# Two-layer recommender on one core: the stage between the row stream and the dense products rebuilt

## The chip, the cores and the metric

One core of a Trainium2 chip runs the whole program. The metric is the device time of one execution in microseconds; the kernel before was timed in three runs and its median is 742.17 us.

## The reference

For each of 2048 samples the reference looks up an item row and a user row of 128 values and 100 history rows of the user table, scores each history row by its dot product with the user row and sums the rows by score. The three vectors side by side (384 values) go through two dense layers, each with a batch normalisation over the samples and the activation "dice" over the features, and a last dot product:

```python
scores = jnp.einsum('bhd,bd->bh', hist_emb, user_emb)
user_his_emb = jnp.einsum('bh,bhd->bd', scores, hist_emb)
x = jnp.concatenate([items_emb, user_his_emb, user_emb], axis=1)
x = _dice(_batchnorm(x @ W1 + b1, g1, be1), a1)      # 384 -> 1024
x = _dice(_batchnorm(x @ W2 + b2, g2, be2), a2)      # 1024 -> 512
return x @ W3 + b3

def _batchnorm(x, gamma, beta):
    mu, var = x.mean(axis=0, keepdims=True), x.var(axis=0, keepdims=True)
    return (x - mu) / jnp.sqrt(var + BN_EPS) * gamma + beta
def _dice(x, alpha):
    avg = x.mean(axis=1, keepdims=True)
    var = jnp.sum((x - avg) ** 2 + DICE_EPS, axis=1, keepdims=True)
    ps = jax.nn.sigmoid((x - avg) / jnp.sqrt(var))
    return ps * x + (1.0 - ps) * alpha * x
```

All is in float32.

## The kernel before, in words

The samples are sorted and handled in 16 tiles of 128. Four programs run beside each other, on GpSimd, VectorE, ScalarE and TensorE, each in the order in which it is written, and they meet at semaphores; nothing else orders the work.

**The stream.** GpSimd gathers history rows by indirect DMA (L521) into a ring of 16 slots, four slots (a group) at a time. For each group and tile VectorE multiplies the rows by the users, reduces and masks the products (`weigh`, L835 to L850), ScalarE scales the rows by the scores (`scale_rows`, L1234), and TensorE adds them up (`add_rows`, L1507 and L1510). Tile 15 has four groups that are written out and then a loop, which here has one pass, then three slots of an end group (`weigh_end`, L858 to L863; `scale_end`, L1250; `add_end`, L1519). Layer 1 is computed tile by tile in eight blocks of 128 features: the item's and the user's part as soon as they are there (`layer1_own`, L1481, blocks 0 to 3 and 4 to 7 apart), the history's part after the sum (`layer1_pooled`, L1490). ScalarE keeps the result in `h1` (`keep_layer1`, L1216), and VectorE takes its statistics (`layer1_stats`, L828). In tile 15 VectorE aggregates the statistics of tiles 0 to 13 beside the first groups (L918), takes those of tile 14 ahead of the loop (L828, L923) and those of tile 15 straight from PSUM (L973).

**The lead-in.** Behind the last statistics VectorE aggregates tiles 14 and 15 (L976), joins them with those of the other tiles by hand (L980 to L989), ScalarE takes the root (L1293), and VectorE makes scale and shift (L991 to L995). Meanwhile TensorE runs 1 and then 20 matmuls into room that is not read (`keep_busy`, L1470).

**The chunks.** From there on `h1` is handled in nine chunks of samples, 0 and 1 of 128 and 2 to 8 of 256. For each chunk c: the normalisation (scale and shift) of eight blocks, shared between VectorE (L999), ScalarE (`normalise`, L1299) and GpSimd (L557), as `by_other` says; the mean over the features by TensorE with a matrix of 1/1024 (`average`, eight matmuls, L1601, or from chunk 4 on `average_sum`, L1609, one matmul on sums that VectorE has halved three times, `halve_blocks`, L1033 to L1040); the deviation (`center`, VectorE, L1007); its square (`square`, ScalarE, L1320 and L1323); the sum of squares by TensorE with a matrix of ones (`variance`, L1617 and L1622), from chunk 1 on over halved squares (`halve_squares`, L1017 to L1023); the reciprocal root (`take_root`, ScalarE, L1307); the product with it (`scale`, VectorE, L1049); the sigmoid (`open_gate`, ScalarE, L1330), which uses another function table than the root, so that a table load of ScalarE stands between them; and the mix (VectorE, L1058). Then come the products with W2, four output blocks of 8 matmuls (`product`, TensorE, L1586), and ScalarE keeps them (`keep_layer2`, L1337). On TensorE the order is: averages 0 and 1, variance 0, averages 2 and 3, variance 1, product 0, variance 2, product 1, and from chunk 2 on product(c, 0), variance(c + 1), product(c, 1), average_sum(c + 2), product(c, 2), product(c, 3). On VectorE: centre 0 and 1, scale 0, halved squares 1, mix 0, centre 2, scale 1, halved squares 2, mix 1, scale 2, centre 3, mix 2, and then a loop over the chunks from 3 on. After product 8 comes the second normalisation and dice with the samples on the partitions; the change doesn't touch it.

## Time and profile before

| | |
|---|---|
| median of 3 runs | 742.17 us (741.68 to 744.93) |
| the profiled execution | 743.27 us |
| its span in the profile | 741.5 us |
| TensorE, matmuls busy | 568.5 us, 77% |
| VectorE busy | 499.1 us, 67% |
| ScalarE busy | 343.3 us, 46% |
| GpSimd busy | 486.6 us, 66% |

The span runs from the first to the last instruction; the execution's own time is 1.8 us longer. Engines are PE (TensorE's matmuls), PEld (its weight loads), DVE (VectorE), ACT (ScalarE) and POOL (GpSimd). A matmul in float32 leaves two records in the trace, so "x16" are eight matmuls. PEclk is the granted clock of TensorE as a share of full speed.

### The profile page before, as it was taken

The page shows a single profiled execution, that of the slowest core. Times are in us where ns is not written, and L with a number is a line of the kernel's source. Part 1 is how long each engine was busy: PE and PEld are TensorE (multiplying, and loading weights), DVE is VectorE, ACT ScalarE, POOL GpSimd, SP SyncE. Part 2 cuts the span into 40 slices and gives each one's busy share as a digit, 9 for nine tenths or more (in the row PEclk, how much of TensorE's full clock was granted, in tenths as well). Part 3 has the DMA queues.
Part 4 walks back from the last instruction along what each step waited for, and adds up shares of the span by engine and source line. Part 5 has one row for each costly group of instructions (what it writes and reads, how often), then busy time and mean ns, then how long its engine had stood idle before and what let it go on. Part 6 is the DMA issues. An engine that isn't in the chain of part 4 may idle for free.

```text
span 741.5 us, 13806 instructions
## 1 busy us (share of the span) xinstructions
PE 568.5 (77%) x3161; PEld 457.3 (62%) x3161; DVE 499.1 (67%) x1327; ACT 343.3 (46%) x879; POOL 486.6 (66%) x580
## 2 busy tenths in 40 slices
PE   4566577767777676768686885967848999999998
PEld 4553355446555454546464663755627998888888
DVE  8674848384757575756838567576475689887377
ACT  4023253325344252525243443443526888875276
POOL 7677777777777777777777777777774525700064
PEclk9878696859687887788696978888869999999999
DMA  6422222222222221222222222222221000000000
GB/s 200 127 51 53 53 52 52 54 54 54 55 52 52 54 54 50 54 54 54 54 54 52 53 55 54 54 54 52 53 54 33 1 1 2 0 1 1 0 1 1
DMA packets 17229, 34.51 MB, mean 47 GB/s; under 512 B 8104, under 2 KB 8400, under 8 KB 17168
## 3 DMA queue, kind: packets, MB, share of 16 engines
q0 software_dynamic: 14208, 29.13, 15.9%
q1 hardware_dynamic: 2960, 4.67, 1.9%
q8 instruction: 26, 0.43, 0.3%
q14 instruction: 35, 0.29, 0.1%
HBM read 33.76 MB, written 0.01 MB: 46 GB/s over the span
## 4 chain that ended last, share of the span: by engine, by line
PE 38%; issue 25%; DVE 9%; POOL 9%; DMA 8%; ACT 7%; ACTq 2%; DVEq 1%; POOLq 1%
PE ps L1586 14%; POOL rows L521 9%; DMA rows<-in_L_rec_user_table_dram,slot_idx 8%; PE ps L1510 5%; PE ps L1421 4%; ACT scaled L1234 3%; PE ps L1543 2%; DVE prod L835 2%; PE ps L1523 2%; ACTq L1234 1%; DVE work L841 1%; PE ps L1490 1%; PE ps L1437 1%; PE ps L1601 1%; ACT end_rows L1250 1%
## 5 line engine op out<-in xcount | busy, mean ns | idle before, releaser
L521 POOL DMA_INDIRECT rows<-in_L_rec_user_table_dram,slot_idx x432 | 407.6, 944 | 135.7 <-issue 114.3
L1510 PE MATMUL ps<-scaled,ident 128*128 (+1 forms) x204 | 135.0, 750 | 119.2 <-ACT scaled L1234 119.2
L1234 ACT ACTIVATE scaled<-rows,work (+1 forms) x408 | 130.9, 399 | 129.2 <-DVE work L845 103.7
L835 DVE TENSOR_TENSOR prod<-rows,ps 128x512 f32<-128x512 f32 x122 | 83.4, 683 | 138.9 <-POOLq L528 134.4
L1510 PEld LDWEIGHTS ps<-scaled,ident 128*128 128x128 f32 x204 | 36.3, 223 | 158.4 <-issue 148.4
L1586 PE MATMUL ps<-h,w 128*128 128x256 f32 (+1 forms) x576 | 113.1, 356 | 0.0
L1586 PEld LDWEIGHTS ps<-h,w 128*128 128x128 f32 x576 | 99.6, 191 | 11.4
L841 DVE TENSOR_REDUCE work<-prod 128x512 f32 (+1 forms) x122 | 83.6, 686 | 9.7
L1421 PEld LDWEIGHTS ps<-wide,h 128*128 128x128 f32 x512 | 75.3, 230 | 12.5 <-issue 12.5
L1421 PE MATMUL ps<-wide,h 128*128 128x104 f32 x512 | 74.7, 311 | 0.0
L1481 PEld LDWEIGHTS ps<-both_T,w 128*128 128x128 f32 x512 | 62.0, 192 | 13.8 <-issue 13.8
L1481 PE MATMUL ps<-both_T,w 128*128 128x128 f32 x512 | 62.4, 275 | 0.0
L557 POOL TENSOR_SCALAR h<-h,scale,shift 128x256 f32<-128x256 f32 (+1 forms) x29 | 22.0, 770 | 36.5 <-DVE h L1058 26.2
L575 POOL TENSOR_SCALAR wide<-wide,scale,shift 128x512 f32<-128x512 f32 x1 | 0.9, 912 | 67.1 <-DVE shift L1106 67.1
L712 DVE SCALAR_TENSOR_TENSOR h<-ps,col_no 128x1024 f32<-128x1024 f32 (+1 forms) x34 | 39.1, 1158 | 7.8 <-ACT ranked L1197 5.8
L1523 PE MATMUL ps<-end_rows,ident 128*128 128x512 f32 x30 | 21.7, 811 | 28.3 <-ACT end_rows L1250 28.3
L1197 ACT ACTIVATE ranked<-ps 128x104 f32<-128x104 f32 x16 | 4.1, 257 | 81.4 <-PE ps L1421 81.4
L1268 ACT ACTIVATE both_T<-ps 128x384 f32<-128x384 f32 (+1 forms) x16 | 7.7, 483 | 73.0 <-PE ps L1546 73.0
L1216 ACT ACTIVATE h<-ps,par 128x128 f32<-128x128 f32 x128 | 36.4, 375 | 8.5 <-PE ps L1490 7.8
L845 DVE SCALAR_TENSOR_TENSOR work<-wide,ends_f,work (+1 forms) x122 | 27.5, 225 | 17.2 <-DVE work L841 11.5
L1437 PE MATMUL ps<-wide 128*128 128x128 f32 x160 | 26.6, 303 | 4.7 <-DVE wide L720 4.7
L1490 PE MATMUL ps<-both_T,w 128*128 128x128 f32 x240 | 29.4, 276 | 0.6 <-ACT both_T L1268 0.6
(230 smaller groups left out, 918.0 us busy)
## 6 DMA issues: line engine op xcount, KB each, us to landing
rows<-in_L_rec_user_table_dram,slot_idx POOLq DMA_INDIRECT x432, 2.5
w<-in_L_rec_W_dram SPq DMA_DIRECT2D x1, 2048.0 KB, 16.9
w<-in_L_rec_W_dram SPq DMA_DIRECT2D x1, 1536.0 KB, 8.4
h<-in_r_history_users_dram SPq DMA_DIRECT2D x2, 400.0 KB, 3.8
wide<-in_L_rec_user_table_dram,own_idx POOLq DMA_INDIRECT x5, 6.3
wide<-in_L_rec_item_table_dram,own_idx POOLq DMA_INDIRECT x5, 6.6
last_row<-in_L_rec_user_table_dram SPq DMA_DIRECT2D x1, 64.0 KB
last_item<-in_L_rec_item_table_dram SPq DMA_DIRECT2D x1, 64.0 KB
```

What stands on the lines that cost most here:

```text
L521: nc.gpsimd.indirect_dma_start(rows[:, s, :], None, user_table, bass.IndirectOffsetOnAxis(slot_idx[:, s:s + 1], 0)).then_inc(landed[s], 16)
L712: nc.vector.scalar_tensor_tensor(places[:, of, j, :], rank.rearrange("p (m j) -> p m j", j=2)[:, of, j].unsqueeze(2).to_broadcast(shape), ...
L835: nc.vector.tensor_tensor(prod[:, :, :], rows[:, at, :], user_now.unsqueeze(1).to_broadcast([P, GROUP, D]), ALU.mult).then_inc(multiplied, 1)
L841: nc.vector.tensor_reduce(raw[:, pair], prod[:, :, :], AX_X, ALU.add).then_inc(dotted, 1)
L1216: nc.scalar.activation(h1[:, m, t * P:(t + 1) * P], l1_ps[:, m, :], ACT.Identity, bias=b1c[:, m:m + 1]).then_inc(l1_kept, 1)
L1234: sc = nc.scalar.activation(to, rows_flat[:, bass.ds(at + j * D, D)], ACT.Copy, scale=score[:, bass.ds(pair + j, 1)])
L1421: mm = nc.tensor.matmul(rows_ps, places[:, m, j, :], people[:, 2 * m + j, :], start=(j == 0 and m == 0), stop=(j == 1 and m == M1 - 1), sk ...
L1481: nc.tensor.matmul(l1_ps[:, m, :], w1[:, k, m * P:(m + 1) * P], both_T[:, of:of + P], start=(k == 0 and m == blocks.start), stop=False, sk ...
L1490: mm = nc.tensor.matmul(l1_ps[:, m, :], w1[:, 1, m * P:(m + 1) * P], pooled_T[:, :] if t == TILES - 1 else both_T[:, 2 * P:3 * P], start=F ...
L1510: mm = nc.tensor.matmul(ps[:, 1, :], ident[:, :], scaled[:, bass.ds(at, GROUP * D)], start=first, stop=False, skip_group_check=True)
L1523: mm = nc.tensor.matmul(quarter_ps, ident[:, :], end_rows[:, :, :], start=False, stop=False, skip_group_check=True)
L1586: mm = nc.tensor.matmul(l2_ps[c % 2][:, o, 0:w], w2[:, k, o * P:(o + 1) * P], h1[:, k, chunk(c)], start=(k == 0), stop=(k == M1 - 1))
```

## The change

What it does:

- **End slots.** The three slots of the end group are weighed one by one, each by one instruction that multiplies by a mark (made early, `mark_end`) and sums with an accumulator. ScalarE writes them to other room than TensorE reads, without waiting for TensorE.
- **Layer 1 of tile 15** lies in four banks of PSUM, two blocks in each, and is handed on in pairs of blocks in place of fours.
- **Statistics.** Those of tiles 0 to 13 are written as a triplet (count, mean, count times variance) ahead of tile 14's, so that one aggregation per block takes all of them; the joining by hand goes, and ScalarE's root reads its result.
- **Pivot.** In tile 15 TensorE computes the mean of `be1` over the features (one matmul of 8 columns, behind `layer1_own(15, 4..8)`), and VectorE, ahead of the loop over the last groups, reduces it and makes two multiples.
- **Table load.** The reciprocal root's table is loaded ahead of ScalarE's loop in tile 15, not behind it.
- **Chunks 0 and 1, variance.** ScalarE squares h1 minus the pivot straight from the normalised blocks, not the deviation; TensorE sums the squares (chunk 0: eight matmuls between those of the average; chunk 1: one, on halved squares); ScalarE squares the mean minus the pivot, times 32; VectorE subtracts the two (`find_variance`).
- **Normalisation.** Chunk 0: eight blocks on VectorE (before, five, and three on ScalarE). Chunk 1: two on ScalarE and six on GpSimd (six and two). Chunk 3: all on GpSimd (before, three).
- **Sums.** The means of chunks 1 and 3 come from blocks halved on VectorE and one matmul each.
- **Order.** Average 2 comes ahead of product 0, variance 2 and the mean of chunk 3 lie between the parts of product 1; gates 0 and 2 come in halves (before, only gate 0); mix 2 comes ahead of centre 3. `keep_busy` is 10 in place of 20.

The diff, cut to its core:

```diff
-    DIRECT = 4
+    SUMMED = (1,) + tuple(range(3, len(spans)))
+    HALVED = (0, 2)
+    ROOT_D1 = 32.0
...
+        last_l1_ps = [ps[:, (2, 5, 3, 0)[m // 2], (m % 2) * P:(m % 2 + 1) * P] for m in range(M1)]
...
         def by_other(c):
-            return range(3, M1) if c == 0 else range(0, M1) if c in (2, 4) else range(5, M1) if c == 3 else range(M1 - 2, M1)
+            return range(2, M1) if c == 1 else range(0, M1) if c < 5 else range(M1 - 2, M1)
...
+            def mark_end(g, bound):
+                nc.vector.tensor_scalar(end_live[:, :], slot_no[:, bass.ds(g * GROUP, END_SLOTS)], bound, None,
+                                        ALU.is_lt).then_inc(end_marked, 1)
+            def weigh_end(g, t):
+                dve.wait_ge(end_marked, 1)
+                for j in range(END_SLOTS):
+                    hold_apart(dve, arrived, g * GROUP + (j + 1))
+                    nc.vector.scalar_tensor_tensor(prod[:, j, :], rows[:, bass.ds((g & (GROUPS - 1)) * GROUP + j, 1), :].squeeze(1),
+                                                   end_live[:, j:j + 1], user_now, ALU.mult, ALU.mult,
+                                                   accum_out=end_score[:, j:j + 1]).then_inc(end_scored, 1)
...
                     layer1_stats(t - 1)
                     dve.wait_ge(stats_done, M1 * t)
+                    dve.wait_ge(bn_step[0], M1)
+                    nc.vector.memset(stats1[:, :, t - 2, 3], float((TILES - 2) * P)).then_inc(bn_step[0], 1)
+                    nc.vector.tensor_tensor(stats1[:, :, t - 2, 4], mv[:, :, 0], b1c, ALU.subtract).then_inc(bn_step[0], 1)
+                    nc.vector.tensor_scalar(stats1[:, :, t - 2, 5], mv[:, :, 1], float((TILES - 2) * P), None, ALU.mult).then_inc(bn_step[0], 1)
...
+                    mark_end(g1, ends_f[:, t + 1:t + 2])
+                    dve.wait_ge(pivot_summed, 1)
+                    nc.vector.tensor_reduce(pivot[:, 0:1], pivot_ps, AX_X, ALU.add).then_inc(pivot_step, 1)
+                    dve.wait_ge(pivot_step, 1)
+                    for i, by in enumerate((-1.0, -ROOT_D1)):
+                        nc.vector.tensor_scalar(pivot[:, 1 + i:2 + i], pivot[:, 0:1], by, None, ALU.mult).then_inc(pivot_step, 1)
                     with dve.Fori(GROUPS, g1 - g0) as r:
                         weigh(group(r), t, ALU.is_ge, from_begin, True)
...
+            def find_variance(c):
+                dve.wait_ge(squares_summed, c + 1)
+                dve.wait_ge(mean_squared, c + 1)
+                nc.vector.tensor_tensor(var_sum[:, c, :], sq_ps[c], mean_sq[:, c, :], ALU.subtract).then_inc(var_found, 1)
...
+            halve_blocks(1, True)
+            halve_blocks(1, False)
+            find_variance(0)
             center(0)
-            center(1)
             scale(0)
             halve_squares(1, True)
+            mix(0)
             halve_squares(1, False)
-            mix(0)
+            dve.wait_ge(mean_squared, 2)
+            center(1)
+            find_variance(1)
+            scale(1)
             center(2)
-            scale(1)
+            mix(1)
+            halve_blocks(3, True)
             halve_squares(2, True)
             halve_squares(2, False)
-            mix(1)
+            halve_blocks(3, False)
             scale(2)
+            mix(2)
             center(3)
-            mix(2)
             for c in range(3, N_SPANS):
...
+                if t == TILES - 1:
+                    act.wait_ge(dried, 1)
+                    nc.scalar.activation(root_dry[:, :], ones[:, 0:1], ACT.Abs_reciprocal_sqrt)
                 with act.Fori(g0 + GROUPS, g1) as g:
                     scale_rows(g, t)
...
+            def square_first(c):
+                parts = M1 // 2 if c == 0 else 1
+                for i in range(parts):
+                    at = slice(i * (M1 // parts), (i + 1) * (M1 // parts))
+                    if c == 0:
+                        act.wait_ge(normed_first, at.stop)
+                    else:
+                        act.wait_ge(normed_other, others(c))
+                        act.wait_ge(normed_act, 2)
+                    nc.scalar.activation(by_block(dev_sq[:, c * M1 * P:(c + 1) * M1 * P], M1)[:, at, :], h1[:, at, chunk(c)], ACT.Square,
+                                         bias=pivot[:, 1:2]).then_inc(first_squared, 1)
+            def square_mean(c):
+                act.wait_ge(avg_ready, c + 1)
+                nc.scalar.activation(mean_sq[:, c, :], avg_ps[c][:, 0:P], ACT.Square, bias=pivot[:, 2:3],
+                                     scale=ROOT_D1).then_inc(mean_squared, 1)
...
-            normalise(0)
+            act.wait_ge(stream_over, 1)
+            act.wait_ge(pivot_step, 3)
             normalise(1)
-            square(0)
-            normalise(3)
+            square_first(0)
+            square_mean(0)
             take_root(0)
-            square(1)
+            square_first(1)
+            square_mean(1)
             open_gate(0)
             take_root(1)
+            open_gate(1)
             square(2)
-            open_gate(1)
+            keep_layer2(0)
             take_root(2)
-            keep_layer2(0)
             open_gate(2)
...
                 layer1_own(t, range(4, M1))
+                if t == TILES - 1:
+                    pe.wait_ge(slot_no_made, 4)
+                    pe.wait_ge(par_ready, 1)
+                    nc.tensor.matmul(pivot_ps, mean_of1[:, :], be1c, start=True, stop=True).then_inc(pivot_summed, 1)
                 with pe.Fori(g0 + GROUPS, g1) as g:
                     add_rows(g, t)
...
-            keep_busy(20)
+            keep_busy(10)
...
-            average(0, range(M1))
-            average(1, range(M1))
-            variance(0)
+            average(0, range(0, 4))
+            sum_squares(range(0, 2))
+            average(0, range(4, 6))
+            sum_squares(range(2, 4))
+            average(0, range(6, M1))
+            sum_squares(range(4, M1))
+            average_sum(1)
             average(2, range(M1))
-            average(3, range(M1))
-            variance(1)
-            for o in range(M2):
+            product(0, 0)
+            sum_halved()
+            for o in range(1, M2):
                 product(0, o)
+            product(1, 0)
             variance(2)
-            for o in range(M2):
-                product(1, o)
+            product(1, 1)
+            pe.wait_ge(var_found, 2)
+            product(1, 2)
+            average_sum(3)
+            product(1, 3)
```

## Rows read from the trace of the kernel before

**Rows 1.** The page's first part: busy time, share of the span, instructions.

```profile
PE 568.5 (77%) x3161; PEld 457.3 (62%) x3161; DVE 499.1 (67%) x1327; ACT 343.3 (46%) x879; POOL 486.6 (66%) x580
```

**Rows 2.** Busy time by stretch, all engines (stretch, length, busy, clock, DMA).

```profile
577.00:609.30 32.30, 31.52 (x234) 29.70 (x232) 24.81 (x29) 27.03 (x39) 15.29 (x25) 1.00 0.00 1
...
609.36:707.60 98.24, 98.24 (x456) 86.66 (x457) 71.76 (x84) 61.84 (x78) 25.31 (x37) 1.00 0.00 1
```

**Rows 3.** The chain that ended last, 545 to 741 us: start, length, what.

```profile
583.45 6.91 PE ps L1601 x32
...
609.36 0.67 PE ps L1617 x2
```

**Rows 4.** VectorE in order of time, 552 to 600 us: start, length, line, shapes.

```profile
564.09 0.69 DVE L835 TENSOR_TENSOR prod<-rows,ps 128x512 f32<-128x512 f32 x1 [0.22 <-issue]
...
566.68 0.42 DVE L858 TENSOR_TENSOR prod<-rows,ps 128x256 f32<-128x256 f32 x1 [0.49 <-issue]
...
572.26 1.79 DVE L973 BATCH_NORM_STATS2 stats<-ps 128x6 f32<-128x128 f32 x8 [3.05 <-PE ps L1490]
...
573.96 0.70 DVE L976 BATCH_NORM_AGGREGATE mv_end<-stats 128x2 f32<-128x12 f32 x8
...
575.30 0.17 DVE L989 TENSOR_TENSOR bn_v<-bn_v,bn_r 128x8 f32<-128x8 f32 x1
...
576.23 0.17 DVE L995 TENSOR_TENSOR shift<-par,bn_m 128x8 f32<-128x8 f32 x1
```

**Rows 5.** TensorE in order of time, 552 to 600 us.

```profile
564.86 1.95 PE L1481 MATMUL ps<-both_T,w 128*128 128x128 f32 x16
...
567.71 1.16 PE L1507 MATMUL ps<-ident,end_rows 128*128 128x128 f32 x8 [0.90 <-ACT end_rows L1234]
...
569.62 1.07 PE L1519 MATMUL ps<-ident,end_rows 128*128 128x128 f32 x6
...
571.06 2.05 PE L1490 MATMUL ps<-pooled_T,w 128*128 128x128 f32 x16
...
590.42 7.31 PE L1586 MATMUL ps<-h,w 128*128 128x128 f32 x64
```

**Rows 6.** TensorE in order of time, 536 to 562 us, with the idle time before.

```profile
541.92 1.55 PE L1510 MATMUL ps<-scaled,ident 128*128 x2 [4.59 <-ACT scaled L1234]
...
551.16 2.08 PE L1507 MATMUL ps<-ident,end_rows 128*128 128x128 f32 x8 [2.42 <-ACT end_rows L1234]
...
561.01 1.16 PE L1507 MATMUL ps<-ident,end_rows 128*128 128x128 f32 x8 [1.69 <-ACT end_rows L1234]
```

**Rows 7.** Busy time by stretch of 2 us, with the granted clock.

```profile
542.00:544.00 2.00, 1.47 (x2) 0.21 (x2) 0.73 (x2) 0.00 (x0) 1.42 (x2) 0.62 0.22 57
...
556.00:558.00 2.00, 1.62 (x14) 1.62 (x15) 0.88 (x3) 2.00 (x7) 1.39 (x3) 0.97 0.14 33
```

**Rows 8.** VectorE in order of time, 576 to 606 us.

```profile
579.40 1.22 DVE L1007 TENSOR_TENSOR work<-h,ps 128x1024 f32<-128x1024 f32 x1 [1.53 <-PE ps L1601]
...
585.78 0.69 DVE L1017 TENSOR_TENSOR rows<-rows 128x512 f32<-128x512 f32 x1
...
587.58 1.41 DVE L1058 SCALAR_TENSOR_TENSOR h<-work,over,h 128x512 f32<-128x512 f32 x2 [0.33 <-ACT work L1330]
...
588.91 2.28 DVE L1007 TENSOR_TENSOR work<-h,ps 128x2048 f32<-128x2048 f32 x1
...
603.33 2.48 DVE L1058 SCALAR_TENSOR_TENSOR h<-work,over,h 128x1024 f32<-128x1024 f32 x2 [0.16 <-ACT work L1330]
```

**Rows 9.** GpSimd in order of time, 552 to 611 us.

```profile
576.51 6.99 POOL L557 TENSOR_SCALAR h<-h,scale,shift 128x128 f32<-128x128 f32 x13 [10.31 <-DVE shift L995]
...
605.91 4.25 POOL L557 TENSOR_SCALAR h<-h,scale,shift 128x256 f32<-128x256 f32 x2 [7.70 <-DVE h L1058]
```

**Rows 10.** ScalarE in order of time, 552 to 605 us.

```profile
585.54 1.28 ACT L1330 ACT_TABLE_LOAD   x1
...
603.26 1.91 ACT L1320 ACTIVATE rows<-work 128x2048 f32<-128x2048 f32 x1
```

More of the change, by code:

```diff
@@ L25 @@
 TOP = 8
-END_PARTS = ((0, 2), (2, 1))
+END_SLOTS = GROUP - 1
 OWN_SLOTS = 5
@@ L256, in recommender_kernel @@
         var_ps = ps[:, 6, 0:CHUNK]
+        sq_ps = [ps[:, 6 - 3 * c, 0:P] for c in range(2)]
+        pivot_ps = ps[:, 6, 2 * P:2 * P + M1]
         counted_ps = [ps[:, i, :] for i in range(3)]
@@ L1516, in add_end @@
                 if t == TILES - 1:
-                    for j in range(sum(n for _, n in END_PARTS)):
+                    for j in range(END_SLOTS):
                         pe.wait_ge(slot_scaled, j + 1)
-                        mm = nc.tensor.matmul(pooled_ps, end_rows[:, j, :], ident[:, :], start=False, stop=False,
+                        mm = nc.tensor.matmul(pooled_ps, scaled[:, j * D:(j + 1) * D], ident[:, :], start=False, stop=False,
                                               skip_group_check=True)
@@ L1612, in variance, with sum_halved @@
+            def sum_halved():
+                pe.wait_ge(sq_summed, 1)
+                nc.tensor.matmul(sq_ps[1], ones[:, :], sq_sum[:, 0:P], start=True, stop=True).then_inc(squares_summed, 1)
             def variance(c):
                 w = spans[c][1]
[L1614 to L1623 removed]
@@ L1624, in variance @@
-                mm.then_inc(var_ready, 1)
-            average(0, range(M1))
-            average(1, range(M1))
-            variance(0)
+                pe.wait_ge(rooted, c)
+                pe.wait_ge(sq_summed, c)
+                nc.tensor.matmul(var_ps[:, 0:w], ones[:, :], sq_sum[:, 0:w], start=True, stop=True).then_inc(var_ready, 1)
+            average(0, range(0, 4))
[3 more added lines that the diff above has]
+            average(0, range(6, M1))
```

185 lines of the change are left out of this document (89 added, 96 removed).

## The prediction

> **What bounds the kernel now.** I read the busy times first, then a table of busy time by stretch, then the chain that ended last, and then the engines one by one in order of time from 540 to 610 us. TensorE is the busiest engine, at 77% of the span [rows 1], but that is an average over two stages. Up to some 566 us the kernel walks its stream of history rows, and TensorE has gaps. From 609.36 to 707.60 us it is busy for all of the 98.24 us, and from 577.00 to 609.30 for 31.52 of 32.30 [rows 2]. So whatever moves TensorE's step at 609.36 us (the sum of chunk 3's squares) moves the end by as much: nothing behind that step is changed, and TensorE has no idle time there that could take up a delay. The chain agrees: it passes through the averages of chunks 2 and 3 at 583.45 and through the chunk 3 sum at 609.36 [rows 3]. The reader is to see three anchors: 564.09 (the last full group is weighed [rows 4]), T0, the moment that the first normalisation's scale and shift are ready (576.23 + 0.17 = 576.40 [rows 4]), and 609.36, which is T0 + 32.96. I work out what the change does to T0 and then to the distance from T0.
>
> **Lead-in, what it costs.** In tile 15 VectorE gets seven small instructions between the tile's statistics and the loop that weighs the last full group: memset, subtraction, multiplication, the end marks, the reduction of the pivot and its two scalings. Independent steps of 8 columns follow each other in 0.1 us and dependent ones in 0.2: the six instructions from the join of mean to aggregated variance end at 575.47, 0.81 after the statistics are aggregated (573.96 + 0.70) [rows 4]. Their cost alone is under 1 us. Not so the wait among them. The reduction waits for `pivot_summed`, and the pivot's matmul stands on TensorE behind `layer1_own(15, 4..8)`, which runs from 564.86 to 566.81 [rows 5]. What is queued behind the waiting reduction on VectorE is the weighing of the last full group, which began at 564.09 after 0.22 us of loop set-up [rows 4]. With the matmul (8 columns, no row; between 0 and 0.25, since 16 matmul records of 128 columns take 1.95 [rows 5]; I take 0.2) the reduction starts at 567.05, its two followers end by 567.5, and with 0.1 to 0.2 of loop set-up the weighing starts at 567.6 in place of 564.09: **+3.5 us**. It is all on the path, since ScalarE scales that group next and TensorE adds it at 567.71 [rows 5]. If the wait were over already (bound below: the small instructions alone) it would be 0.8.
>
> **Lead-in, what it saves.** The three end slots: each is now one instruction with an accumulator, and ScalarE scales them into free room without waiting for TensorE. Before, the add of the last group began at 567.71, TensorE's three end adds at 569.62 and they were paced by ScalarE to 570.69 (1.07 for 6 records, where 16 take 1.95) [rows 5]. After, they follow three fillers directly and take 0.7: -0.5. VectorE's part (0.42 + 0.42 + 0.22 for the first two slots alone, the first of these in [rows 4]; now about 1.3 for all three) is no longer last. Layer 1's eight blocks: statistics start after two blocks, not four. TensorE starts at 571.06 and takes 2.05 [rows 5]; VectorE starts at 572.26 and needs 1.79 [rows 4]. After, it is TensorE that paces it, ending 573.11 + 0.15 + two steps of 0.22 = 573.65 for 574.05: -0.4. The join of two variances (0.81, above) goes, because the aggregate reads the joined triplets directly: -0.8. The last three products keep their number, one less in sequence behind the root: -0.1. The table load that moves ahead of the loop took 1.28 us of ScalarE in an idle place and goes to another (ScalarE waits there for the same weighing). Sum for T0: +3.5 - 0.5 - 0.4 - 0.8 - 0.1 = **+1.7 us**.
>
> **TensorE's clock in the lead-in.** TensorE now has nothing from about 567.0 until the last group is scaled at about 571.2, 4.2 us. In this trace it idled 4.59 us before 541.92 [rows 6], and the granted clock fell from full to one half, 1.2 of 2.4 GHz (0.62 on the mean over 542 to 544); it rose again by 556 to 558 (0.97) [rows 7], after TensorE had worked almost without a gap since 551.16. After an idle time of 1.69 us before 561.01 it stayed at full [rows 6]. 4.2 us is nearer to the first. At half clock the same add of a group takes 2.08 us (551.16) for 1.16 (567.71) [rows 5, 6]. If it rises as it did there, 4.8 us of work run at half, which costs 2.4; 1.2 + 0.8 + 0.7 + 2.05 us of TensorE's work stand behind 571.2 in sequence, so the bounds are 0 and 4.7, the latter if all of it runs at half. I take **+2.0**, since part of the half-clock stretch may fall into the idle time.
>
> **Chunks 0 to 3, VectorE.** Before, TensorE was the bound here: product(0,0) began only at 590.42 [rows 5], T0 + 14.0, behind the averages of chunks 2 and 3. The change takes seven matmuls of 128 columns and seven of 256 from TensorE (16 records of 128 take 1.95, and 32 of 256 take 6.91 [rows 3, 5]: 1.6 + 3.0 = 4.6 us). It puts them on VectorE: halvings for chunks 1 and 3, two subtractions for the variances, three more normalised blocks. VectorE's prices by size [rows 8]: 512 columns 0.69, 1024 1.23, 2048 2.28, a mix of 1024 columns 1.41 (two instructions) and of 2048 2.48; by the slope between them 256 columns cost 0.43 and 128 cost 0.29. From the sums of chunk 1 to `sq_summed` of chunk 3, in program order: halvings of chunk 1's blocks 1.41; two subtractions 0.58; centres and scales of chunks 0 and 1 4.92; halved squares of chunk 1 1.41; mixes 0 and 1 2.82; centres 2 and 3 4.56; halved blocks of chunk 3, halved squares of chunks 2 and 3, 2.35 each, 7.05; first half-sum of chunk 4 1.23; scale 2 in halves 2.46; mix 2 2.48. Sum 28.9 us. It can't start before GpSimd has chunk 1's six blocks (13 blocks took 6.99, 0.5 each [rows 9], so T0 + 3.1). So even without a wait it ends at T0 + 32.0, and before it was 32.96: the 4 us taken off TensorE are worth 1 us at the most.
>
> To this come waits. (a) centre 3 now stands behind mix 2 and directly ahead of chunk 3's halving, which needs ScalarE's square of it, 1.91 us [rows 10]; before, mix 2 lay between them and hid it. +1.9. (b) gate 0 needs a table load of 1.28 [rows 10] behind square_first(1) and square_mean(1): VectorE waits 0.5 before mix 0. (c) The two roots of chunks 0 and 1 are on VectorE's path with 0.1 to 0.3 each after other work: 0.4. (d) The subtraction of chunk 1's variance needs `sum_halved`, which stands on TensorE behind product(0,0) and average(2), and average(2) needs GpSimd's eight blocks of chunk 2. GpSimd is slowed while VectorE works on two operands in SBUF: two blocks took 4.25 us from 605.91 on, while VectorE did its halvings [rows 9]. VectorE does 5 us of such work (halvings of chunk 1, mix 0) in just this stretch. I count chunk 2 ready at T0 + 10.4 to 11.7, the subtraction at T0 + 13 to 14 where VectorE is there at T0 + 12.1: +1.2 (bounds 0 and 2). Sum: 32.0 + 1.9 + 0.5 + 0.4 + 1.2 = T0 + 36.0, against T0 + 32.96: **+3.0 us** (bounds -1.0 and +4.5). The halves of gate 2 are in this: VectorE, not ScalarE, is last there.
>
> **A rule beside it.** GpSimd's 13 blocks from 576.51 on took 0.54 us each though VectorE ran its five normalisations beside the first of them, so the row shows no stop there [rows 9]. The Trainium skill (GPSIMD Engine Reference, 1. Specifications) says that GpSimd shares its SBUF interfaces with VectorE, and contends also with VectorE instructions in a 2-port perf mode, which by that page a single-source normalisation could be. By that rule eight normalisations in place of five would hold chunk 1's six blocks back to about T0 + 4.7, and the sum would be 1.6 us more.
>
> **TensorE's gaps there.** TensorE now waits about 2 us before variance(2) and 4 us before variance(3) (product(2,0) starts at about T0 + 28.5, takes 3.5, and the halving ends at T0 + 36). The second is again near the 4.59 of rows 6, and behind it TensorE is the bound to the end, so each us at half clock costs half a us: 0 if it stays at full and 2.4 if it recovers as in rows 6 and 7. I take **+1.7**.
>
> **The sum.** +1.7 + 2.0 + 3.0 + 1.7 = +8.4 us. The profiled execution took 743.27 us (span 741.5 and 1.8 around it), so 751.7; the median of the runs shown is 742.17, 1.1 lower, so I forecast 750.6 for the median.
>
> **Rivals.**
>
> - All waits as above but the clock stays at full: +4.7, 746.9. For it: 1.69 us of idleness left the clock alone. Against: 4.2 us is far nearer to 4.59.
> - VectorE is not the bound in the chunks, TensorE is: product(0,0) starts at T0 + 10.9 (chunk 2 ready at T0 + 10.4) for T0 + 14.0, and 0.65 us of sums moved behind it come off, -2.45. With +1.7 and the clock's 2.0 that is +1.3, 743.5. For it: TensorE's 31.52 of 32.30 us; against: the sum of 28.9.
> - The other side: the pivot's matmul is served before VectorE asks, and TensorE bounds the chunks. T0 comes 1.8 us less the 0.8 of small instructions sooner, and GpSimd is not slowed, so that product(0,0) starts at T0 + 9.7 (centre 0 ends at 6.2, the average behind it takes 3.5), 4.3 less 0.65 sooner: -1.0 - 3.65 = -4.65, 737.5. It needs `pivot_summed` before 564.1; TensorE's order of work speaks against it, since its last layer 1 blocks end at 566.81.
> - Slower than forecast: the lead-in's work all at half clock (+4.7 for 2.0) and the later one at its 2.4: +11.8, 754.
>
> **From cases to numbers.** Chances: forecast 0.50, full clock 0.17, TensorE-bound chunks 0.12, faster 0.07, slower still 0.14. Half a per cent is 3.7 us, about what a measurement of this kernel can tell from no change. Slower by more: 0.50 + 0.14 + most of 0.17 = 0.79. Within: 0.12 and the rest, 0.14. Faster: 0.07. The likeliest case alone gives 748 to 753.5; the range that takes in the full clock and the dearest half-clock stretches is 744.5 to 755.
>
> **What would show it.** In the changed trace: an idle VectorE of 2.5 us or so before a reduction of 8 columns that TensorE releases; TensorE idle for 4 us ahead of the last group's add, and the granted clock at 0.5 just behind; T0 1.5 to 4 us later; centre 3 behind mix 2, followed by an idle VectorE of 1.9 us; TensorE's chunk 3 sum 34 to 37 us behind T0 with an idle time of 3 to 4 us before it; then no idle time to the last product. Wrong would be: no wait at the reduction (then the whole sum loses 3.5 and the clock's 2.0), or a chunk 3 sum at under T0 + 33.

## The result, and where the time went

The changed kernel takes 752.98 us (median of 8 runs, 752.54 to 754.02), the kernel before 742.51 in 8 runs beside it: 10.5 us slower, a ratio of 1.0136 with a 95% interval of 1.0119 to 1.0153 (here and below the ratio is an estimate over the runs, not the quotient of the two medians). Its profiled execution took 751.81 us for 743.27.

The page's first lines of the changed kernel: span, busy times, and the granted clock in 40 slices.

```profile
span 750.0 us, 13740 instructions
...
PE 566.0 (75%) x3115; PEld 454.0 (61%) x3115; DVE 506.4 (68%) x1342; ACT 339.9 (45%) x872; POOL 493.5 (66%) x589
...
PEclk9777687768788677869688887987978989999999
```

VectorE has 7 us more of work and TensorE 2.5 us less than in [rows 1], as the change intends, and the span is 8.5 us longer. In the clock row, slices 31 and 33 (562 to 581 and 600 to 619 us) show an 8, where the row of the kernel before shows 9 from slice 31 to the end.

The stream ends at a slightly different time in each profiled run, so I measure from one anchor that all kernels share: S, the start of tile 14's statistics on VectorE (562.01 before, 560.72 after), then T0 (scale and shift ready), V (the sum of chunk 3's squares starts on TensorE), and the end of the span. In us:

| | S to T0 | T0 to V | V to the end | S to the end |
|---|---|---|---|---|
| before | 14.39 | 32.96 | 132.14 | 179.49 |
| changed | 18.47 | 37.25 | 133.56 | 189.28 |
| difference | +4.08 | +4.29 | +1.42 | +9.79 |
| forecast | +3.7 | +3.0 | +1.7 | +8.4 |

The profiled changed run had its S 1.3 us sooner, which is why its span differs by 8.5 only. The medians differ by 10.5; the 0.7 us between that and the 9.79 lie in how the one profiled execution of each kernel stands to its median.

**The lead-in.** VectorE in order of time in the changed kernel: start, length, line, shapes, and in brackets the idle time before and what ended it.

```profile
560.72 1.64 DVE L848 BATCH_NORM_STATS2 stats<-h 128x6 f32<-128x128 f32 x8 [1.39 <-ACT h L1262]
...
565.68 0.17 DVE L950 TENSOR_REDUCE pivot<-ps 128x1 f32<-128x8 f32 x1 [2.81 <-PE ps L1627]
...
566.30 0.69 DVE L855 TENSOR_TENSOR prod<-rows,ps 128x512 f32<-128x512 f32 x1 [0.20 <-issue]
...
568.84 0.35 DVE L882 SCALAR_TENSOR_TENSOR prod<-rows,end_live,ps 128x128 f32<-128x128 f32 x1 [0.51 <-issue]
...
575.71 1.84 DVE L1003 BATCH_NORM_STATS2 stats<-ps 128x6 f32<-128x128 f32 x8 [5.77 <-PE ps L1548]
...
577.46 0.78 DVE L1009 BATCH_NORM_AGGREGATE mv_end<-stats 128x2 f32<-128x15 f32 x8
...
578.27 0.17 DVE L1011 TENSOR_TENSOR bn_m<-mv_end,par 128x8 f32<-128x8 f32 x1
...
579.02 0.17 DVE L1019 TENSOR_TENSOR shift<-par,bn_m 128x8 f32<-128x8 f32 x1
```

The second line is the change's wait: 2.81 us idle until TensorE's pivot matmul. Behind it the last full group is weighed at 566.30, 5.58 us behind S, where the first of [rows 4] was 2.08 behind it: 3.50 us later. The end slots are the line at 568.84: 0.35 us and 0.08 for the accumulator, three times. The aggregate over five triplets (0.78 for eight) takes the place of an aggregate and six small steps.

TensorE in the same stretch, to be read against [rows 5]:

```profile
565.36 0.29 PE L1627 MATMUL ps<-par,mean_of 128*128 128x8 f32 x2
...
569.92 2.08 PE L1565 MATMUL ps<-ident,end_rows 128*128 128x128 f32 x8 [4.27 <-ACT end_rows L1280]
...
573.06 1.49 PE L1577 MATMUL ps<-ident,scaled 128*128 128x128 f32 x6
...
574.92 2.09 PE L1548 MATMUL ps<-pooled_T,w 128*128 128x128 f32 x16
```

The pivot's matmul ends at 565.65, and TensorE then stands idle for 4.27 us. The next add takes 2.08 us and not 1.16. Busy time by stretch shows why (stretch, length, busy time and count of PE, PEld, DVE, ACT, POOL, then the granted clock, DMA):

```profile
568.00:570.00 2.00, 0.08 (x1) 0.08 (x1) 1.39 (x8) 1.41 (x5) 0.00 (x0) 0.55 0.00 0
...
570.00:572.00 2.00, 2.00 (x10) 2.00 (x10) 0.00 (x0) 0.74 (x3) 0.00 (x0) 0.50 0.04 8
...
576.00:578.00 2.00, 2.00 (x21) 2.00 (x20) 2.00 (x15) 1.76 (x7) 0.00 (x0) 1.00 0.00 0
...
580.00:616.00 36.00, 28.82 (x200) 26.74 (x199) 31.30 (x39) 23.48 (x32) 22.87 (x33) 0.95 0.00 1
...
616.44:715.00 98.56, 98.56 (x450) 86.73 (x451) 71.49 (x84) 61.96 (x78) 24.53 (x36) 0.98 0.00 1
```

0.55 and 0.50 from 568 to 572, full again from 576: one half-clock stretch lies on the way to T0. A second one lies in the 36 us from 580 on (602.3 to 605.8 us). A third begins just ahead of V, at 616 us, and ends before 620; behind V TensorE is busy for all of the 98.56 us, as in [rows 2], at 0.98 of the clock for 1.00.

**The chunks.** VectorE from T0 (579.19) on:

```profile
582.29 0.97 DVE L1069 TENSOR_TENSOR w<-h 128x512 f32<-128x512 f32 x1 [0.86 <-POOL h L577]
...
587.17 1.01 DVE L1044 TENSOR_TENSOR rows<-rows 128x512 f32<-128x512 f32 x1
...
592.08 0.28 DVE L1058 TENSOR_TENSOR var_sum<-ps,mean_sq 128x128 f32<-128x128 f32 x1
...
598.90 1.49 DVE L1044 TENSOR_TENSOR rows<-rows 128x1024 f32<-128x1024 f32 x1
...
606.15 2.48 DVE L1096 SCALAR_TENSOR_TENSOR h<-work,over,h 128x1024 f32<-128x1024 f32 x2
...
608.55 2.29 DVE L1031 TENSOR_TENSOR work<-h,ps 128x2048 f32<-128x2048 f32 x1
...
612.88 1.23 DVE L1044 TENSOR_TENSOR rows<-rows 128x1024 f32<-128x1024 f32 x1 [2.04 <-ACT rows L1379]
```

Compare with [rows 8]: the same halving of 512 columns takes 0.97 and 1.01 us for 0.69. That of chunk 2's squares, 1024 columns, takes 1.49 us; in the kernel before it is this line:

```profile
593.23 1.24 DVE L1017 TENSOR_TENSOR rows<-rows 128x1024 f32<-128x1024 f32 x1 [0.91 <-ACT rows L1320]
```

Mixes 0 and 2 and the centres are as before; mix 1 takes 1.71 us for 1.42 (at 596.13 in the chain below). At 612.88 VectorE has stood idle for 2.04 us for ScalarE's square of the centre that ended at 610.84. TensorE starts the first product at T0 + 10.3 for T0 + 14.0, as it should, but then waits twice for VectorE, 3.15 and 2.69 us, where it was busy for 31.52 of 32.30 us before [rows 2]:

```profile
589.47 1.95 PE L1649 MATMUL ps<-h,w 128*128 128x128 f32 x16
...
602.20 1.06 PE L1692 MATMUL ps<-sq_sum,ones 128*128 128x256 f32 x2 [3.15 <-DVE sq_sum L1053]
...
616.44 1.19 PE L1692 MATMUL ps<-sq_sum,ones 128*128 128x256 f32 x2 [2.69 <-DVE sq_sum L1053]
```

The chain that ended last (start, length, what) now runs through VectorE and, at its beginning, GpSimd; before, it ran through TensorE's averages:

```profile
579.80 2.40 POOL h L577 x5
...
582.29 0.98 DVE w L1069
...
596.13 1.71 DVE h L1096 x2
...
610.94 1.92 ACT rows L1379
```

### The profile page after: what moved, and what is told of

Read it like the earlier page. It is cut to its first block, busy times and chain, and to the rows that moved or that the text cites. A ratio compares the mean times of both kernels' runs of the same rounds, so it can differ in the third digit from the quotient of the medians.

```text
span 750.0 us, 13740 instructions
## 1 busy us (share of the span) xinstructions
PE 566.0 (75%) x3115; PEld 454.0 (61%) x3115; DVE 506.4 (68%) x1342; ACT 339.9 (45%) x872; POOL 493.5 (66%) x589
## 4 chain that ended last, share of the span: by engine, by line
PE 30%; issue 29%; POOL 12%; DVE 12%; DMA 8%; ACT 6%; ACTq 2%; DVEq 1%; POOLq 1%
PE ps L1649 13%; POOL rows L541 10%; DMA rows<-in_L_rec_user_table_dram,slot_idx 8%; PE ps L1568 3%; PE ps L1479 3%; ACT scaled L1280 2%; DVE prod L855 2%; PE ps L1601 2%; DVE work L861 1%; POOL wide L521 1%; ACTq L1280 1%; PE ps L1581 1%; PE ps L1746 1%; PE ps L1565 1%; PE ps L1495 1%
## 5 line engine op out<-in xcount | busy, mean ns | idle before, releaser
L1649 PE MATMUL ps<-h,w 128*128 128x256 f32 (+1 forms) x576 | 116.0, 362 | 0.0
L1649 PEld LDWEIGHTS ps<-h,w 128*128 128x128 f32 x576 | 102.4, 196 | 12.2
L1479 PE MATMUL ps<-wide,h 128*128 128x104 f32 x512 | 76.2, 315 | 1.0 <-POOL wide L517 1.0
L577 POOL TENSOR_SCALAR h<-h,scale,shift 128x256 f32<-128x256 f32 (+1 forms) x38 | 28.9, 774 | 38.7 <-DVE h L1096 24.4
```

The source lines that it names most:

```text
L1479: mm = nc.tensor.matmul(rows_ps, places[:, m, j, :], people[:, 2 * m + j, :], start=(j == 0 and m == 0), stop=(j == 1 and m == M1 - 1), sk ...
L1649: mm = nc.tensor.matmul(l2_ps[c % 2][:, o, 0:w], w2[:, k, o * P:(o + 1) * P], h1[:, k, chunk(c)], start=(k == 0), stop=(k == M1 - 1))
```

## The experiments

**The lead-in's savings alone.** The kernel before with the new end slots, banks and pairs, joined statistics, table load and 10 fillers, and without pivot and new chunks:

```diff
-                for i, (j, n) in enumerate(END_PARTS):
+                for j in range(END_SLOTS):
...
+                    mark_end(g1, ends_f[:, t + 1:t + 2])
                     with dve.Fori(GROUPS, g1 - g0) as r:
...
+                nc.vector.bn_aggr(mv_end[:, m, :], joined[:, m, :]).then_inc(aggregated, 1)
...
-            keep_busy(20)
+            keep_busy(10)
```

> The kernel before with the new lead-in alone (end slots one by one, layer 1 of tile 15 in four banks and handed on in pairs, statistics joined by the aggregate, table load moved, 10 fillers), without the pivot; the chunks as before. Theory A (the lead-in's savings are real and the chunks are what costs): T0 1.0 to 1.8 us sooner and 1.5 to 2.2 us less than the kernel before, about 740.5. Rival (TensorE's averages of chunks 0 to 3 bound the chunks whatever T0 is): under 0.5 us.

741.12 us, beside 742.51: a ratio of 0.9986 (0.9972 to 0.9999). S to T0 is 13.03 us for 14.39, and T0 to V is 32.95 for 32.96. So 1.4 us are saved, a little under the 1.5 to 2.2 expected, and come through whole in the trace: TensorE's averages, whose start hung on 20 fillers before, follow T0. The interval of the ratio reaches to within 0.1 us of no change, so it is the unchanged T0 to V, and not the median, that speaks against the rival. (I had put 1.8 on the same items; see below.)

**The stall alone.** The kernel before with the pivot's matmul behind the last layer 1 blocks and VectorE's three instructions ahead of the loop:

```diff
                 layer1_own(t, range(4, M1))
+                if t == TILES - 1:
+                    nc.tensor.matmul(pivot_ps, mean_of1[:, :], be1c, start=True, stop=True).then_inc(pivot_summed, 1)
...
+                    dve.wait_ge(pivot_summed, 1)
+                    nc.vector.tensor_reduce(pivot[:, 0:1], pivot_ps, AX_X, ALU.add).then_inc(pivot_step, 1)
```

> The kernel before with the pivot alone: its matmul behind the last layer 1 blocks of tile 15, and VectorE's reduction and two scalings ahead of the loop; nothing reads them. Theory A: 3.0 us of wait and small instructions plus 2 us of half clock, so 4.5 to 5.5 us slower than before, about 747.3. Theory C (stall without a clock effect): 3.2 us slower. Theory B (off the path): under 1 us slower.

747.96 us for 742.51, 5.5 us slower (ratio 1.0081, 1.0054 to 1.0107). S to T0 is 19.57 us, 5.18 more than before, T0 to V again 32.96. The pivot's wait with the half clock behind it, for a result that nothing here reads, is half of the whole loss. Theory A holds.

**The stall without the idle TensorE.** The changed kernel with fillers behind the pivot's matmul:

```diff
                     nc.tensor.matmul(pivot_ps, mean_of1[:, :], be1c, start=True, stop=True).then_inc(pivot_summed, 1)
+                    keep_busy(17)
```

> The changed kernel with 17 filler matmuls (3.7 us at full clock) behind the pivot's matmul, in TensorE's idle time of 4.27 us. VectorE's wait stays. Theory A (that idle time halves the clock): the granted clock stays at full through the lead-in, the steps from the last group's add to the layer 1 blocks take 1.16 and not 2.08 us and so on, 1.5 to 2.5 us less than the changed kernel, about 751. Theory C (the clock does not hang on that idle time): no difference.

TensorE in order of time:

```profile
565.24 4.04 PE L1528 MATMUL ps<-ident 128*128 128x128 f32 x34
...
569.67 1.16 PE L1565 MATMUL ps<-ident,end_rows 128*128 128x128 f32 x8 [0.38 <-ACT end_rows L1280]
...
571.33 0.83 PE L1577 MATMUL ps<-ident,scaled 128*128 128x128 f32 x6
```

The wait is as long as before, but the add takes 1.16 us and the end slots 0.83 for 1.49. S to T0 is 16.29 us for 18.47: the clock's share of the lead-in is 2.18 us, as theory A has it. The median is 752.09, only 0.9 less than the changed kernel's and less than the 1.5 to 2.5 expected; its four runs (750.96 to 753.67) overlap with those of the changed kernel, so it is the trace that decides here. By the trace much of the gain was given back. With the clock at full in the lead-in, the next half-clock stretch fell on the average of chunk 2 (584.7 to 588.1 us), which took 5.41 us for 3.72, and T0 to V grew from 37.25 to 37.89. TensorE has idle times of 0.95 and 0.84 us just ahead of it, in both kernels. From V to the last product it is 99.75 us for 99.53. Behind the last product this profiled run took 0.8 us more than the changed kernel's; runs of kernels that are alike there differ by up to 1.3 us (34.0 to 35.3), so I don't count that as an effect of the edit.

**No stall.** The changed kernel with the pivot's matmul moved up in TensorE's program, ahead of the third group's add:

```diff
+                if t == TILES - 1:
+                    nc.tensor.matmul(pivot_ps, mean_of1[:, :], be1c, start=True, stop=True).then_inc(pivot_summed, 1)
                 add_rows(g0 + 2, t)
```

> The changed kernel with the pivot's matmul ahead of the third group's add in tile 15, so that it is over before VectorE asks. Theory A (VectorE's wait of 2.8 us, and the half clock that TensorE's idle time behind it brings, are on the path): 5 to 6 us less than the changed kernel, about 747.5; no half clock from 568 to 575. Theory B (the wait only moves VectorE ahead of other limits, the stream's last rows among them): 1 to 2 us less, about 751.5. Theory C (the stall is on the path but the clock falls for another reason): 3.3 us less, about 749.7.

747.88 us, 5.1 less (ratio to the kernel before 1.0073, 1.0052 to 1.0094), and no half clock from 568 to 575 us: theory A. TensorE:

```profile
557.56 0.29 PE L1621 MATMUL ps<-par,mean_of 128*128 128x8 f32 x2
...
566.70 1.16 PE L1565 MATMUL ps<-ident,end_rows 128*128 128x128 f32 x8 [1.50 <-ACT end_rows L1280]
...
580.52 5.41 PE L1664 MATMUL ps<-h,mean_of 128*128 128x256 f32 x16 [0.84 <-DVE work L1031]
```

S to T0 is 13.39 us. Set beside each other, these kernels take the lead-in apart step by step: 14.39 before; -1.36 for the savings (13.03); +0.36 for the pivot's small instructions (13.39); +2.90 for the wait (16.29); +2.18 for the clock (18.47). The average of chunk 2 at 580.52 pays for it here as well, and VectorE now does what I had forecast: it waits 1.21 us for the sum that stands behind it.

```profile
587.98 0.29 DVE L1058 TENSOR_TENSOR var_sum<-ps,mean_sq 128x128 f32<-128x128 f32 x1 [1.21 <-PE ps L1686]
...
595.75 0.85 DVE L1047 TENSOR_TENSOR rows<-rows 128x512 f32<-128x512 f32 x1
```

The experiments from here on that name the early pivot are made on this kernel, whose S to T0 is 13.39, T0 to V 37.88 and V to the end 133.82.

**Centre 3 ahead of mix 2 again**, with chunk 3's mean one product earlier:

```diff
             scale(2)
-            mix(2)
             center(3)
+            mix(2)
...
             product(1, 1)
+            average_sum(3)
             pe.wait_ge(var_found, 2)
             product(1, 2)
-            average_sum(3)
```

> The kernel with the early pivot, centre 3 ahead of mix 2 again, and chunk 3's mean one product earlier on TensorE (behind product(1,1)), so that centre 3 finds it. Theory A: the square of chunk 3 lies beside mix 2, VectorE's wait of 2.04 us goes, the sum of chunk 3's squares comes 2.0 us sooner, while product(2,0) starts later by up to 2 and uses up TensorE's wait of 2.69; the time is 2 to 3 us less, about 745.3. Rival: mix 2 is what TensorE waits for, and the 2 us come back there: no difference.

746.63 us, 1.3 less. VectorE and then TensorE:

```profile
604.88 2.29 DVE L1031 TENSOR_TENSOR work<-h,ps 128x2048 f32<-128x2048 f32 x1 [0.81 <-PE ps L1673]
...
607.08 2.47 DVE L1096 SCALAR_TENSOR_TENSOR h<-work,over,h 128x1024 f32<-128x1024 f32 x2
...
609.47 1.22 DVE L1044 TENSOR_TENSOR rows<-rows 128x1024 f32<-128x1024 f32 x1
```

```profile
613.11 0.67 PE L1692 MATMUL ps<-sq_sum,ones 128*128 128x256 f32 x2 [0.91 <-DVE sq_sum L1053]
```

The square now lies beside the mix, and VectorE goes from mix 2 to the halving without a wait. T0 to V is 36.45 us, 1.4 less; VectorE pays back 0.81 of the 2.04 while it waits for the mean. TensorE's gap shrinks from 2.69 to 0.91 us, the clock stays at full behind it, and V to the end is 132.09 for 133.82, the value of the kernel before. S to the end is 181.93 for 185.09, 3.2 less; the median moved by less than half of that, and the profiled run's S was 2.9 us later, so part of the gain may be hidden in the stream's spread. Theory A for the order; its size in the median stays uncertain.

**The same order in the kernel before**, one edit:

```diff
             scale(2)
-            center(3)
             mix(2)
+            center(3)
```

> The kernel before with one edit: mix 2 ahead of centre 3. Theory A (centre 3 directly ahead of the halving lays ScalarE's square of it open): VectorE waits for the whole gate 2 before mix 2 and for the square behind centre 3, the sum of chunk 3's squares comes 4.5 to 5 us later (T0 + 37.7), TensorE waits 5 us there and runs some of what follows at half clock; 5 to 7 us slower than before. Rival (TensorE hides the order): under 1 us.

748.66 us beside 743.68 (ratio 1.0070, 1.0050 to 1.0090). VectorE:

```profile
602.40 2.48 DVE L1058 SCALAR_TENSOR_TENSOR h<-work,over,h 128x1024 f32<-128x1024 f32 x2 [2.36 <-ACT work L1330]
...
604.80 2.28 DVE L1007 TENSOR_TENSOR work<-h,ps 128x2048 f32<-128x2048 f32 x1
...
609.12 1.23 DVE L1017 TENSOR_TENSOR rows<-rows 128x1024 f32<-128x1024 f32 x1 [2.04 <-ACT rows L1320]
```

Theory A: 2.36 us idle ahead of mix 2, for the whole gate (0.16 in [rows 8]), and 2.04 behind centre 3, for its square. T0 to V is 37.21 for 32.96, +4.25, and V to the end +1.57: the half clock again, behind a gap of 4.85 us on TensorE. The changed kernel's gates in halves remove the first wait, and not the second.

**GpSimd held back** from VectorE's halvings:

```diff
                 if c > 3:
                     pool.wait_ge(dice_done, 2 * (c - 3))
+                if c in (3, 4):
+                    pool.wait_ge(sq_summed, c - 2)
```

> The kernel with the early pivot; GpSimd begins chunk 3 only when chunk 1's squares are halved and chunk 4 only when chunk 2's are. Theory A (VectorE's halvings are slowed by GpSimd beside them): chunk 1's squares take 0.69 + 0.43 + 0.29 for 1.01 + 0.61 + 0.53, chunk 2's last two 0.69 + 0.43 for 0.85 + 0.66, what GpSimd works beside instead (mix 2, chunk 3's blocks) gets slower; 0 to 1 us less in all. Rival (the halvings are slow because of their operands' places): the same durations as before the hold.

VectorE:

```profile
582.64 0.69 DVE L1046 TENSOR_TENSOR rows<-rows 128x512 f32<-128x512 f32 x1
...
594.93 0.69 DVE L1049 TENSOR_TENSOR rows<-rows 128x512 f32<-128x512 f32 x1
...
600.21 2.88 DVE L1098 SCALAR_TENSOR_TENSOR h<-work,over,h 128x1024 f32<-128x1024 f32 x2
```

The 512 columns take 0.69 us for 1.01, and those of chunk 2 0.69 for 0.85, at the same places in the program with the same operands: it is GpSimd's work beside them that slows them. What GpSimd does beside instead gets slower (mix 2, 2.88 for 2.48). T0 to V is 36.23 us, 1.65 less. Theory A holds for the durations. Not all of the 1.65 us need be theirs: in this profile the average of chunk 2 ran at full clock (3.72 us for 5.41), and VectorE's wait of 1.21 us behind it was gone; the next experiment, in which that average is at half clock on both sides, prices the holds at 1.51. The time is 748.36, no less: V to the end is 135.81, 2.0 more. TensorE's gap before V grew to 3.11 us, and 5.9 us at half clock lie behind V, so that the last product came 1.2 us later (100.99 us behind V for 99.75); the other 0.75 lie behind the last product. The larger part of the gain in one stage was lost to the clock of the next.

**Both.** The early pivot, the order and the holds:

```diff
             scale(2)
-            mix(2)
             center(3)
+            mix(2)
...
             product(1, 1)
+            average_sum(3)
...
             product(1, 2)
-            average_sum(3)
...
+                if c in (3, 4):
+                    pool.wait_ge(sq_summed, c - 2)
```

> The kernel with the early pivot, with both: centre 3 ahead of mix 2 with chunk 3's mean one product earlier, and GpSimd's chunks 3 and 4 held back until chunks 1 and 2 have their squares halved. Theory A (the two prices add): the sum of chunk 3's squares at T0 + 35 (36.45 and 36.23 with either alone, 37.9 with neither, 32.96 in the kernel before), T0 to the end 167 us (165.1 in the kernel before, 170.9 in the changed one), about 745. Rival (the holds only move the slow halvings on): T0 + 36.4.

T0 to V is 34.94 us, 1.51 less than with the order alone: the two prices nearly add (1.43 + 1.65, and 2.94 together), as theory A has it, and 2.0 us above the kernel before remain. T0 to the end is 168.34 us, 1.3 more than expected. 744.46 us for 743.68 in the same runs (ratio 1.0017, 1.0000 to 1.0035): with its three faults mended, the new chunk stage is still no faster than the old. S to the end is 181.76 us for 179.49; 1.25 of these 2.27 us lie behind the last product, where the two kernels are alike.

**Chunk 3's mean back on TensorE:**

```diff
-            halve_blocks(3, True)
...
-            halve_blocks(3, False)
...
             product(1, 0)
+            average(3, range(M1))
             variance(2)
```

> The kernel with the early pivot, and chunk 3's mean taken by eight matmuls behind product(1,0), as before the change, with no halving of its blocks on VectorE. Theory A (VectorE is the bound of the chunks): it loses 2.3 us of halvings, TensorE's 3.5 us lie in its wait before the sum of chunk 2's squares; that sum comes 1.2 us sooner, that of chunk 3 2.3 us sooner (T0 + 35.5 for T0 + 37.9), the time is 2.3 to 3.5 us less than with the early pivot, about 745. Theory B (TensorE is the bound): 3 us of matmuls more, 3 us slower, about 751.

748.69 us for the 747.88 of the early pivot: no gain, and not the 3 us of theory B either. Both theories missed: VectorE lost 2.3 us of work, but the average, in front of the sum of chunk 2's squares in TensorE's program, held that sum to T0 + 24.58 for 23.64, and VectorE waited 2.81 us for its root:

```profile
599.25 2.35 DVE L1087 TENSOR_TENSOR work<-work,ps 128x1024 f32<-128x1024 f32 x2 [2.81 <-ACT ps L1352]
```

TensorE:

```profile
598.57 8.98 PE L1647 MATMUL ps<-h,w 128*128 128x128 f32 x64
...
611.91 1.19 PE L1690 MATMUL ps<-sq_sum,ones 128*128 128x256 f32 x2 [4.36 <-DVE sq_sum L1053]
```

What was taken off one engine stood in the way on the other. Neither engine alone bounds this stage: between T0 and V each waits for the other in turn.

**Fillers in TensorE's two gaps:**

```diff
             product(1, 0)
+            pe.wait_ge(var_found, 2)
+            for _ in range(9):
+                nc.tensor.matmul(ps[:, 3, 2 * P:3 * P], ident[:, :], ident[:, :], start=True, stop=True)
             variance(2)
...
                 product(c, 0)
+                if c == 2:
+                    for _ in range(10):
+                        nc.tensor.matmul(ps[:, 1, 0:P], ident[:, :], ident[:, :], start=True, stop=True)
```

> The kernel with the early pivot, and filler matmuls of 128 columns in the two gaps of TensorE: 9 (1.95 us) before the sum of chunk 2's squares and 10 (2.2 us) before that of chunk 3. Theory A (the half clock from 598 and from 612 us comes from these gaps): both stay at full, product(1,1) and product(2,1) run at full clock, 1.0 to 1.7 us less, about 746.5. Rival (gaps of 2.4 to 2.7 us do nothing to the clock): no difference.

746.84 us, 1.0 less, but the four runs of the one kernel overlap with those of the other; the trace is clearer. The granted clock is full from 586.4 us to the last product. From V to the last product it is 98.06 us for 99.75, as long as in the kernel before; V to the end is 132.86 for 133.82 and T0 to V 37.50 for 37.88. Theory A: behind gaps of 2.4 and 2.7 us the clock was halved, and with the fillers, which leave gaps of 0.35 and 1.70 us, it stays at full. The rival falls.

**A version that beats both.** The lead-in alone, with six and not five blocks of chunk 0 on VectorE:

```diff
-            return range(3, M1) if c == 0 else ...
+            return range(2, M1) if c == 0 else ...
```

> The kernel before with the new lead-in alone, without the pivot, and with six and not five blocks of chunk 0 on VectorE (two on ScalarE). Theory A (the lead-in's 1.4 us come through; the first average waits for ScalarE's third block): 0.3 to 0.5 us less than with five, 1.7 to 2.0 us less than the kernel before, about 740.7. Rival (noise of the stream hides it): within 0.3 us of the run with five.

741.91 us beside 743.68 in the same runs: ratio 0.9976 (0.9966 to 0.9987), 1.8 us faster than the kernel before, which itself is 10.5 faster than the changed one. T0 to V is 32.79 us for the 32.95 of the lead-in with five blocks, so the sixth block is worth 0.16 by the trace and not the 0.3 to 0.5 I expected; S to the end is 178.37 for 178.16. That is the rival's case: what beats the kernel before is the lead-in, and the sixth block can't be told from no change.

## Why the prediction came out as it did

The direction, the range (744.5 to 755) and the two main mechanisms, the wait in the lead-in and VectorE as the bound of the chunks, were right. The forecast of 750.6 was 2.4 us short of 752.98: 1.4 in its terms (8.4 for 9.79), 0.3 because the kernel before came to 742.51 and not 742.17, and 0.7 between the profiled executions and the medians. Some of its steps missed, and errors of opposite sign partly cancelled, so part of the agreement is luck. Two of its signs were missed narrowly: V came at T0 + 37.25, for 34 to 37, and TensorE's idle time ahead of it was 2.69 us, for 3 to 4.

- **The wait in the lead-in, +3.5.** Right: 3.50 us later at the last full group by the trace; by the experiments 2.90 of wait, 0.36 of the pivot's small instructions and 0.23 of the four other small instructions.
- **The lead-in's savings, -1.8.** Slightly too large. By the trace of the lead-in alone, the end slots gave 0.49, the pairs 0.40 and the joined statistics 0.79, as put, but the aggregate over five triplets takes 0.08 more than the old one and the last 0.1 didn't come: 1.6. The 1.36 of that kernel are net of the 0.23 of small instructions, which I had counted with the wait. (In the working for the pairs, 573.11 + 0.15 + two steps of 0.22 is 573.70, not 573.65.)
- **The clock in the lead-in, +2.0.** Right: TensorE was idle for 4.27 us, the clock fell to one half, and it cost 2.18.
- **VectorE as the bound of the chunks, +3.0.** Right in kind, too small: +4.29. VectorE began its halvings at T0 + 3.1, as put. From there to the last of them it worked for 30.5 us where I had put 28.9, and stood idle for 3.5 (0.33, 0.44, 0.67 and 2.04) where I had put 4.0. The 1.9 us for the square laid open were 2.04. The 0.67, ahead of scale 2, I had not put; the early pivot has 0.27 there, where TensorE's sum of chunk 2's squares takes 0.67 us and not the 1.06 of the half clock. Missed was that GpSimd slows VectorE: I had GpSimd slowed by VectorE, from [rows 9], and priced VectorE's own halvings at the undisturbed durations of [rows 8]. In the changed kernel the halvings of chunk 1's blocks, of its squares and of chunk 2's take 2.16, 2.15 and 3.08 us for 1.41, 1.41 and 2.35, and mix 1 takes 1.71 for 1.41: 2.5 us in all by their lengths. They overlap a little, so the path grew by less (the 1.6 us above).
- **The wait for chunk 1's sum behind the average of chunk 2, +1.2.** Wrong for this kernel: the line at 592.08 has no idle time. It appeared, with 1.21 us in the early pivot, only where the half clock fell on that average. This term, which did not come, hid part of what the slow halvings added.
- **The rule of the Trainium skill beside it.** GpSimd's first six blocks ended at 579.80 + 2.40, T0 + 3.0, with eight VectorE normalisations beside them. The Trainium skill (GPSIMD Engine Reference, 1. Specifications) has GpSimd contend with VectorE both in its 2-port mode and with two SBUF inputs; by the first, the prediction estimated, the six blocks would have ended at T0 + 4.7, and this trace does not show it; with the second the slowed halvings agree (1.01 us for 0.69).
- **The clock behind V, +1.7.** Near in size: 1.47 to the last product by the trace, 1.42 to the end. But the gaps were not those that I had put: 3.15 us for 2 before the sum of chunk 2's squares, 2.69 for 4 before V. I had argued from a gap near 4.59 us. That one of 2.69 also halved the clock stood in none of my rows, so the size is luck in part.
- **The rivals.** The full clock (746.9) is excluded by the granted clock; TensorE as the bound of the chunks (743.5) by its two waits of 3.15 and 2.69 us; the faster case by the 2.81 us of VectorE's wait. The slower case (754) is nearer to 752.98 than the forecast is, but not by its mechanism: the half clock in the lead-in cost 2.18 us and not 4.7, and behind V 1.47 and not 2.4.

What stays open: why the half-clock stretch falls on the average of chunk 2 in some runs and not in others. It did in the profiles of six kernels with the early pivot or the filled stall, and not in that of the one with the holds alone, though the kernel with both edits runs the same program up to there and had it. No run here separates what decides it. Open too is why the stretch from the last product to the end takes between 34.0 and 35.3 us in profiles of kernels that are alike there.

## What to carry to other kernels

Before work goes from the busiest engine to another, add up that other engine's program between two points that both kernels pass: here 28.9 us of VectorE's work that could not begin before T0 + 3.1 stood in a stage of 32.96, so that at most 1 us could be gained, whatever TensorE lost. A tiny instruction that waits for a late producer costs what is queued behind it, here 3.3 us and another 2.2 of clock for a reduction of eight columns; put it behind the critical step, or its producer ahead. And keep something between an operation and the next step that needs another engine's answer to it: centre, square, halving back to back lays the square open.

## What the runs showed of the hardware

VectorE's additions of two operands in SBUF took 1.01 us for 0.69 (512 columns), 0.61 for 0.42 (256) and 0.53 for 0.29 (128) while GpSimd worked on SBUF beside them, and the shorter times once GpSimd was held back. Not each one is slowed: the 1024 columns at 597.76 us of the changed kernel took 1.21 us, and its mix 0 1.42, with GpSimd busy beside both. GpSimd's own instruction is slowed too (two blocks in 4.25 us [rows 9]). VectorE's normalisations (one operand) and centres (one operand in PSUM) show neither.

The granted clock fell to half after idle times of TensorE of 1.97 us (the kernel with the holds), 2.36 and 2.69 (the early pivot) and 3.15 (the changed kernel) inside otherwise dense work; 1.96 in the kernel with both edits and 1.70 behind the fillers left it at full. From V to the last product, where TensorE is never idle, it takes 98.06 us at full clock, and with a half-clock stretch at its start 99.53 (the changed kernel), 99.75 (the early pivot) and 100.99 (the one with the holds). Keeping the clock at full in one place could move a half-clock stretch to another: of the 2.18 us saved so in the lead-in, 0.64 were lost again before V.
